# A recommendation tower with ten tables picked on TensorE: three groups of 4, 3 and 3 tables become two groups of five

## The edit

The ten picked tables stand in two groups of five instead of three groups of four, three and three. A one-hot has five rows of 256, each in a slot of 258, so that two elements stay free between rows; it is written from 1,280 ids that lie in one run. The ring has three buffers instead of four. A one-hot does not wait any more for the one-hot ahead of it to have finished. In phase 0 TensorE waits for each table by itself instead of for its group, and the splitting of the tables is placed otherwise between the one-hots. A group's products are kept in three banks of accumulators instead of two.

```diff
--- before.py
+++ after.py
@@ -21,7 +21,7 @@
 PAIRS = SLOTS * COLS // 2
 
 
-PICKED = [[(9, 4, 4)], [(1, 7, 3)], [(2, 9, 2), (23, 1, 1)]]
+PICKED = [[(1, 7, 3), (2, 9, 2)], [(9, 4, 4), (23, 1, 1)]]
 NK = len(PICKED)
 IN_GROUP = [[s + k * step for s, step, count in runs for k in range(count)] for runs in PICKED]
 PICKED_SLOTS = [s for x in IN_GROUP for s in x]
@@ -49,7 +49,9 @@
 RING = 3
 GT = P // 4
 M = 2 * COLS
-OH = 4
+OH = 3
+
+ROW = NS + 2
 
 
 CHUNKS = [range(0, 5), range(5, 11), range(11, 26)]
@@ -83,6 +85,7 @@
 
 
 
+GROUP_BANKS = 3
 FIRST_LAYER_BANK, H2_BANK, Y_BANK, PRODUCT_BANK = 0, 0, 1, 2
 
 
@@ -131,7 +134,7 @@
         ids_wide = sb("ids_wide", [P, NX, NS], F16)
         arrived = sb("arrived", [P, RING, NA, D], F32)
         cols = sb("cols", [P, TP, 2 * GT, SLOTS, 2], F32)
-        onehot = sb("onehot", [P, OH, WIDE, NS], F32R)
+        onehot = sb("onehot", [P, OH, WIDE, ROW], F32R)
         table = sb("table", [P, NX, 2, VQ * D], F32R)
         with nc.sbuf_tensor("raw_d", [P, 2, VQ * D], F32) as raw_d:
             pass
@@ -249,7 +252,7 @@
 
         def group_half(k, x):
 
-            return ps[:, 2 * k + x // 2, NS * (x % 2):NS * (x % 2) + NS]
+            return ps[:, GROUP_BANKS * k + x // 2, NS * (x % 2):NS * (x % 2) + NS]
 
         def h1_half(m):
             return ps[:, FIRST_LAYER_BANK + m // 2, NS * (m % 2):NS * (m % 2) + NS]
@@ -386,25 +389,25 @@
                     last = nc.tensor.matmul(ps[:, 5, g * P:(g + 1) * P], ident16[:], ident16[:], start=True, stop=True)
 
             def pick(n, k):
-                if n == 0:
-                    pe.wait_ge(s_lo, FIRST_OF[k] + len(IN_GROUP[k]))
-                elif k == 0:
+                if n > 0 and k == 0:
                     pe.wait_ge(s_h1_lo, M1 * (n - 1))
                     if n > 1:
                         pe.wait_ge(s_h2, n - 1)
                         pe.wait_ge(s_y, n - 1)
-                else:
-                    for q in (2 * k - 2, 2 * k - 1):
+                if n > 0:
+                    for q in ((0,), (1, 2, 3))[k]:
                         pe.wait_ge(s_prod[q % 2 == 0], quarters_done(TP * n - 1, q))
                 for q in range(VQ):
                     e = entry(n, k, q)
                     pe.wait_ge(s_onehot, e + 1)
                     for x in range(len(IN_GROUP[k])):
+                        if n == 0 and q == 0:
+                            pe.wait_ge(s_lo, FIRST_OF[k] + x + 1)
                         for part in (HI, LO):
 
                             last = nc.tensor.matmul(group_half(k, x),
                                                     table[0:VP, FIRST_OF[k] + x, part, q * D:(q + 1) * D],
-                                                    onehot[0:VP, e % OH, x, :],
+                                                    onehot[0:VP, e % OH, x, 0:NS],
                                                     start=(q == 0 and part == HI and x % 2 == 0),
                                                     stop=(q == VQ - 1 and part == LO), skip_group_check=True)
                     last.then_inc(s_eaten, 1)
@@ -487,7 +490,6 @@
                     pe.wait_ge(s_small, 32)
                 pick(n, 0)
                 pick(n, 1)
-                pick(n, 2)
                 turn(T0, 0)
                 turn(T0, 1)
                 if n > 0:
@@ -534,10 +536,7 @@
                     e = entry(n, k, q)
                     if e >= OH:
                         dve.wait_ge(s_eaten, e - OH + 1)
-
-                    if e > 0:
-                        dve.wait_ge(s_onehot, e)
-                    nc.vector.tensor_scalar(onehot[0:VP, e % OH, 0:count, :],
+                    nc.vector.tensor_scalar(onehot[0:VP, e % OH, 0:count, 0:NS],
                                             ids_wide[0:VP, FIRST_OF[k]:FIRST_OF[k] + count, :],
                                             vocab_f[0:VP, q:q + 1], None, ALU.is_equal).then_inc(s_onehot, 1)
 
@@ -590,19 +589,18 @@
             one_hot(0, 0, range(0, OH))
             split_piece(2)
             split_piece(3)
+            split_piece(4)
             for n in range(PHASES):
                 T0, T1 = TP * n, TP * n + 1
                 one_hot(n, 0, range(OH, VQ))
                 if n == 0:
-                    split_piece(4)
                     split_piece(5)
                     split_piece(6)
-                one_hot(n, 1, range(VQ))
-                if n == 0:
+                    one_hot(0, 1, range(0, 1))
                     split_piece(7)
                     split_piece(8)
                     split_piece(9)
-                one_hot(n, 2, range(VQ))
+                one_hot(n, 1, range(n == 0, VQ))
                 if n == 0:
                     split_piece(10)
                     split_piece(11)
@@ -634,8 +632,6 @@
                 empty_products(dve, copy, V, T1, 1)
                 if n > 0:
                     empty_results(n - 1)
-                if n + 1 < PHASES:
-                    one_hot(n + 1, 0, range(3, OH))
                 empty_products(dve, copy, V, T1, 3)
                 low_dense(n)
             low_pairs(PHASES - 1)
@@ -661,7 +657,7 @@
                 x = 0
                 for s0, step, count in PICKED[k]:
                     dst = cols[:, :, :, s0:s0 + (count - 1) * step + 1:step, :].rearrange("d t g x p -> d x (t g) p")
-                    src = ps[:, 2 * k:2 * k + 2, :].rearrange("d b (h g p) -> d (b h) g p", h=2, p=2)[:, x:x + count]
+                    src = ps[:, GROUP_BANKS * k:GROUP_BANKS * (k + 1), :].rearrange("d b (h g p) -> d (b h) g p", h=2, p=2)[:, x:x + count]
                     last = copy(dst, src)
                     x += count
                 last.then_inc(s_picked, 1)
@@ -715,21 +712,15 @@
             for n in range(PHASES):
                 T0, T1 = TP * n, TP * n + 1
                 if n == 0:
-                    split_piece(4)
-                    split_piece(5)
-                    split_piece(6)
+                    for i in range(5, NX):
+                        split_piece(i)
                 empty_picks(n, 0)
-                if n == 0:
-                    split_piece(7)
-                    split_piece(8)
-                    split_piece(9)
-                empty_picks(n, 1)
                 if n == 0:
                     split_piece(10)
                     split_piece(11)
                 if n > 0:
                     high_pairs(n - 1)
-                empty_picks(n, 2)
+                empty_picks(n, 1)
                 empty_batch(act, copy, S, T0, 0)
                 empty_batch(act, copy, S, T0, 2)
                 if n > 0:
```

## What the kernel has to compute

```python
e = jnp.stack([tbl_0[ids[:, 0]], tbl_1[ids[:, 1]], ..., tbl_25[ids[:, 25]]], axis=1)
combined = jnp.concatenate([dense[:, None, :], e], axis=1)           # 27 rows of 128 for each sample
interactions = jnp.einsum('bfd,bgd->bfg', combined, combined)        # dot products of all pairs
z = jnp.concatenate([dense, interactions[:, _TRIU_I, _TRIU_J]], axis=1)   # pairs with i < j
h = jnp.concatenate([z, dense], axis=1)
h = jnp.maximum(h @ W_top1 + b_top1, 0.0)                            # 607 -> 512
h = jnp.maximum(h @ W_top2 + b_top2, 0.0)                            # 512 -> 256
y = h @ W_top3                                                       # 256 -> 1
```

## Where the time went without the edit

| what | number |
|---|---|
| median of three runs | 401.84 us (401.37 to 402.16) |
| profiled execution: its own time, and its span | 401.99 us, 400.2 us |
| TensorE matmul, busy | 336.2 us (84%) |
| VectorE, busy | 216.0 us (54%), of it one-hots 130.3 us in 192 instructions |
| GpSimd, busy | 279.0 us (70%), of it gathers 278.2 us in 256 instructions, 1,087 ns each; idle before them 79.9 us, 77.7 us of it issue |
| ScalarE, busy | 109.6 us (27%) |
| one-hot of three tables (125x768) and of four (125x1024) | 635 ns and 766 ns |
| VectorE copy out of the accumulators, 128x384 and 128x512 | 559 ns and 694 ns |
| TensorE waiting for gathered rows | 12.8 us in 7 waits, 3.7 us the longest |
| end of the last gather, start of the last tile's turn on TensorE | 358.38 us, 361.16 us |

### Its profile

How to read it: one execution, slowest core, us unless ns; L and a number is a source line. 1 busy time by engine, 2 the same in 40 slices (tenths; PEclk the granted TensorE clock), 3 DMA queues, 4 the chain that set the end, 5 groups by cost and what they waited for, 6 DMA issues and landing times.

```text
span 400.2 us, 10136 instructions
## 1 busy us (share of the span) xinstructions
PE 336.2 (84%) x4266; PEld 327.0 (82%) x4266; DVE 216.0 (54%) x374; ACT 109.6 (27%) x216; POOL 279.0 (70%) x263
## 2 busy tenths in 40 slices
PE   3386589998999789999999599989999599999074
PEld 2386579998999789998999599988999599999064
DVE  2789649835684337835683347635783347633110
ACT  4541532223212321223222222233122231233011
POOL 5878777777777777777777778777877777770000
PEclk9999869999999989999999989999999989999668
DMA  8964353342334133333334223332333323211200
GB/s 232 261 164 120 101 178 116 84 125 67 93 95 121 55 94 93 75 117 94 91 74 123 70 73 103 83 104 91 93 79 112 93 58 95 64 54 44 61 10 1
DMA packets 42051, 38.65 MB, mean 97 GB/s; under 512 B 31188, under 2 KB 33364, under 8 KB 42006
## 3 DMA queue, kind: packets, MB, share of 16 engines
q1 hardware_dynamic: 32535, 21.05, 19.0%
q0 software_dynamic: 8192, 16.79, 15.4%
q10 hardware_dynamic: 1279, 0.16, 0.3%
HBM read 32.39 MB, written 5.59 MB: 95 GB/s over the span
## 4 chain that ended last, share of the span: by engine, by line
POOL 69%; issue 20%; PE 5%; DMA 2%; SPq 2%; DVE 0%; ACT 0%; POOLq 0%; ACTq 0%
POOL arrived L363 69%; PE ps L445 3%; SPq L275 1%; PE ps L438 1%; DMA ids_all<-in_ids_dram 1%; DMA arrived<-in_tbl_dram,ids_all 1%; DMA z_scratch<-prod 1%; SPq L267 1%; PE ps_tr L423 1%; PE ps L476 1%; DMA pairs_f<-z_scratch 0%; POOLq L116 0%; DVE h L563 0%; ACT h L679 0%; DVE prod L244 0%
## 5 line engine op out<-in xcount | busy, mean ns | idle before, releaser
L363 POOL DMA_INDIRECT arrived<-in_tbl_dram,ids_all x256 | 278.2, 1087 | 79.9 <-issue 77.7
L405 PE MATMUL ps<-onehot,table 125*128 125x256 f32 x1280 | 158.6, 287 | 13.2 <-DVE table L551 8.8
L405 PEld LDWEIGHTS ps<-onehot,table 125*128 125x128 f32 x1280 | 156.6, 195 | 14.1 <-DVE table L551 13.7
L540 DVE TENSOR_SCALAR onehot<-ids_wide,vocab_f 125x768 fp32r<-125x768 f16 (+1 forms) x192 | 130.3, 679 | 27.4 <-PE ps L405 12.1
L438 PE MATMUL ps<-cols 128*52 128x52 f32 x2048 | 56.4, 217 | 5.7 <-issue 4.4
L438 PEld LDWEIGHTS ps<-cols 128*52 128x52 f32 x2048 | 53.7, 132 | 8.8 <-issue 5.9
L237 DVE COPY cols<-ps_tr 128x384 f32<-128x384 f32 (+1 forms) x40 | 24.5, 613 | 65.0 <-PE ps_tr L423 64.8
L423 PE MATMUL ps_tr<-ident,arrived 128*128 128x128 f32 x272 | 41.6, 292 | 18.1 <-DMA arrived<-in_tbl_dram,ids_all 12.8
L445 PE MATMUL ps<-pairs_t,w 120*128 120x256 f32 (+1 forms) x288 | 42.5, 294 | 16.0 <-DVE pairs_t L558 16.0
L445 PEld LDWEIGHTS ps<-pairs_t,w 120*128 120x128 f32 (+1 forms) x288 | 38.3, 199 | 17.9 <-DVE pairs_t L558 17.9
L423 PEld LDWEIGHTS ps_tr<-ident,arrived 128*128 128x128 f32 x272 | 33.0, 149 | 20.1 <-DMA arrived<-in_tbl_dram,ids_all 13.6
(11 more groups left out here) (43 smaller groups left out, 94.2 us busy)
## 6 DMA issues: line engine op xcount, KB each, us to landing
z_scratch<-prod SPq DMA_DIRECT2D x64, 84.5 KB
ids_wide<-ids_scratch SPq DMA_DIRECT2D x7, 640.0 KB, 4.0
arrived<-in_tbl_dram,ids_all POOLq DMA_INDIRECT x256
raw_a<-in_tbl_dram SPq DMA_DIRECT2D x4, 448.0 KB
arrived<-in_r_dense_features_dram SPq DMA_DIRECT2D x16, 64.0 KB, 2.6
raw_b<-in_tbl_dram SPq DMA_DIRECT2D x2, 448.0 KB
raw_d<-in_tbl_dram SPq DMA_DIRECT2D x2, 448.0 KB
arrived<-in_tbl_dram SPq DMA_DIRECT2D x2, 448.0 KB
```

Of the source, the lines that this page charges most:

```text
L363: pool.indirect_dma_start(arrived[:, T % RING, a, :], None, tables[f], bass.IndirectOffsetOnAxis(ids_all[:, T, f:f + 1], 0)).then_inc(s_ro ...
L405: last = nc.tensor.matmul(group_half(k, x), table[0:VP, FIRST_OF[k] + x, part, q * D:(q + 1) * D], onehot[0:VP, e % OH, x, :], start=(q == ...
L540: nc.vector.tensor_scalar(onehot[0:VP, e % OH, 0:count, :], ids_wide[0:VP, FIRST_OF[k]:FIRST_OF[k] + count, :], vocab_f[0:VP, q:q + 1], No ...
```

## Timing with the edit

The edit cost 2.6% of the run time.

| what | before | after |
|---|---|---|
| median | 401.84 us (401.37 to 402.68, 5 runs) | 412.71 us (411.9 to 414.84, 5 runs) |
| profiled execution: own time, span | 401.99 us, 400.2 us | 414.84 us, 413.0 us |
| VectorE one-hots, busy | 130.3 us, 192 instructions | 189.1 us, 128 instructions |
| GpSimd gathers, mean of one | 1,087 ns | 990 ns |
| last gather starts | 358.68 us | 343.70 us |

The changed kernel takes 1.0259 times as long (95% interval 1.0231 to 1.0287): it is slower by 10.9 us. The profiled execution after is the slowest of its five, 2.1 us above the median, so sums worked out from the two traces (12.8 us of span) come out that much larger.

A forecast was written before the change was run, and what follows sets the result against it. The prediction took GpSimd and TensorE to bound the steady phases in turn, and TensorE, with VectorE pacing picks, after the change. Its terms, -3 + 2.5 + 1.3, near +0.8 less lost clock dips, gave no change: 401.6 us, range 397 to 407 us.

The forecast's parts named there:

- the balance: Whole kernel: steady phases save 3 us, phase 0 costs 2.5 and the last phase 1.3, near +0.8 us, so no change.
- the six steady phases: Steady phases between phase 0 and the last: each 43.4 us, 0.5 us less than the average, saving 3 us over six.
- One element a cycle, and free gathers: VectorE's one-hots drop to one element a cycle as source and destination divide unlike; GpSimd's gathers come near 0.94 us.
- With the gathers freed, TensorE bounds the phase and VectorE paces the pick: Steady phases: waits for gathered rows go; 13 one-hots at 1.40 us against 1.2 us matmuls end the pick 1.7 us later.
- The time from one one-hot to the next, put at 1.40 us: VectorE in picks: 1.13 us from a second 1,024-wide subtraction, plus 256 elements at the copies' 1.05 ns, make 1.40 us.
- the phase of 41.4 us: TensorE's steady phase, pick to pick, before the change; adding 2.0 us to it gave the forecast phase of 43.4 us.
- Phase 0: Start-up: 16 one-hots at 1.40 us replace 17.7 us, about 5 us more, idle VectorE hiding perhaps half: 2 to 3 us.
- The last phase and the tail: End of the kernel: the last phase pays 1.7 us and saves about 0.4 us of waiting, entered as +1.3 us.
- The way to slower: One-hots at 1.5 us, 1.3 us on seven picks, phase 0 at worst: 409 us, half 405; slower overall had chance 0.44.
- If the rate stays at two elements, GpSimd bounds as before: Alternative case for VectorE's one-hots: should they keep two elements a cycle, GpSimd's gathers would bound the kernel as before.

## Review

### Why the prediction missed: the balance was right in kind, its costs too small

**The main cause.** A one-hot of five tables now comes every 1.454 us, and TensorE eats it in 1.2 us. VectorE therefore paces every pick, and its long one-hots hold up phase 0. What was meant to be won was won (gathers fell from 1,087 to 990 ns on average, and 12.8 us of TensorE's waits for rows went), but it is less. With only three of the five rows compared, in the same layout, the kernel took 383.36 us against 403.31 us for the kernel before: picks of 19.15 us, phases of 41.03 us instead of 44.45 us, and the first steady pick, which is that of phase 1, at 64.02 us instead of 71.82 us (64.32 us before the change). So the whole loss hangs on the length of the one-hots, and not on the new groups: with the gaps taken out, which brings back two elements a cycle, the pick took 19.3 us too, and the first steady pick started at 62.96 us.

**Where the sum was off.** The forecast added up to about +0.8 us, and the traces show +12.8 us. Of the 12.0 us between them, 5.2 us lie in the six steady phases (forecast -3, measured +2.2), 5.0 us in phase 0 (+2.5, +7.5) and 1.8 us in the last phase with the tail (+1.3, +3.1).

**One element a cycle, and free gathers: right.** The prediction read from the unlike division of source (1,280 in one run) and destination (five rows with gaps) that VectorE would drop to one element a cycle, and gathers to 0.94 us. One-hots took 1.54 us, gathers in the picks 0.94 us. The Trainium skill, "VectorE: DVE Perf Modes", section "What auto-detection actually checks", asks for outermost dimensions that are both even or equal before the engine uses its second pair of ports; the trace agrees, with 1.54 us for 1,280 elements in five spaced rows against 0.89 us for the same 1,280 in rows that touch. The rate itself can be read from two lengths: with gaps, 1,280 and 768 ids took 1.54 and 1.01 us, about 1.0 ns for each further element; before, 1,024 and 768 took 766 and 635 ns, about 0.5 ns for each.

**With the gathers freed, TensorE bounds the phase and VectorE paces the pick: right.** TensorE waited 12.8 us for gathered rows before, and its waits after list none; in a pick VectorE wrote 13 one-hots without a break.

**The time from one one-hot to the next, put at 1.40 us: too small, and this is the step that failed in the steady phases.** It was built from subtractions and copies, and neither reads an operand of one number per partition. With a constant in that place the spacing was 1.393 us; with the operand it is 1.454 us. Thirteen times 0.06 us is 0.8 us of pick: 21.84 us instead of the 21 us forecast. A phase became 44.45 us, not 43.4 us; with the constant it took 43.49 us. The other 0.2 us is a misreading: the phase of 41.4 us that the forecast started from was read from a row that lacks the first matmul of its pick (159 of 160), and the whole phase was 41.60 us. The phases before averaged 44.08 us, not 43.9 us. The 3 us that six phases were to save became a loss of 2.2 us.

**Phase 0, put at 2 to 3 us: 7.5 us in the traces, and this is the second step that failed, nearly as large as the first.** The forecast added up VectorE's work until the picks are done, and that was right: the one-hots end at 44.8 us instead of 42.2 us. What it left out is what stands behind them in order: the load of the next phase's ids. VectorE's timeline, the last one-hots of phase 0 after and before, and the first one of phase 1 before:

```profile
34.43 10.36 DVE L539 TENSOR_SCALAR onehot<-ids_wide,vocab_f 125x1280 fp32r<-125x1280 f16 x7
...
36.43 5.76 DVE L540 TENSOR_SCALAR onehot<-ids_wide,vocab_f 125x768 fp32r<-125x768 f16 x8
...
56.68 0.75 DVE L540 TENSOR_SCALAR onehot<-ids_wide,vocab_f 125x1024 fp32r<-125x1024 f16 x1 [1.38 <-DMA ids_wide<-ids_scratch]
```

The chain of waits after, from that load on (start us, length us):

```profile
52.60 7.98 DMA ids_wide<-ids_scratch
...
60.61 1.55 DVE onehot L539
...
63.11 1.45 DVE onehot L539
...
65.17 1.45 DVE onehot L539
...
67.14 4.75 PE ps L441 x128
```

The load of the next phase's ids is issued behind the last weights, at 52.60 us instead of 50.74 us, and lands 7.98 us later instead of 5.94 us. VectorE does its work in order: the first one-hot of phase 1, which needs those ids, starts at 60.61 us instead of 56.68 us, and copies that TensorE needs stand behind it. Three one-hots of 1.54 us instead of 0.74 us then lie between those copies, and the pairs of the second tile start 6.05 us late. They take 4.75 us instead of 3.30 us: from 61 to 72 us the mean granted clock was 0.69 of full, in the same stretch before it was 1.00, so part of it ran at 1.2 GHz in place of 2.4, after TensorE had waited 3.94, 0.68 and 1.01 us. Loading the ids earlier gave back 3.0 us of the 7.5 us (410.55 us in all). With the constant the one-hots were 0.06 us shorter, and the first steady pick still started at 71.69 us, so the 0.06 us explain next to nothing of this loss. The long landing was no accident of one execution: with the constant the load, issued at 52.5 us, took 7.8 us too, but with the wait for the one-hot ahead put back, issued at 54.1 us, it took 5.3 us. Why it is longer in the one place than in the other stays open. The other 4.5 us went only with shorter one-hots: three rows in each gave back 7.8 us in all.

**The last phase and the tail, put at +1.3 us: 3.1 us.** The pick is 2.5 us longer there too, the wait for rows that goes gives back 0.4 us as forecast, and TensorE takes 0.95 us more from the last tile's turn to the end (39.99 us instead of 39.04 us), where rows of the last layers show slower matmuls. That stretch took 38.74 us with the ids loaded earlier and 40.07 us with the constant, so the 0.95 us is not shown to come from the change.

**The way to slower was named, and made too cheap.** The prediction priced it as one-hots at 1.5 us and phase 0 at its worse end, 3 us: 409 us in all and 405 us if half of it came. Its own terms add up to 411 us (401.6 us, 1.3 us on seven picks, 0.5 us in phase 0). Somewhat over half of it came on the spacing (1.454 us, 0.84 us of the 1.3 us on a pick), and phase 0 cost 7.5 us, two and a half times its worst figure.

**"If the rate stays at two elements, GpSimd bounds as before": not as before.** The prediction held that at the old rate GpSimd would bound as it had, at 401.84 us. With rows side by side and thus two elements a cycle, GpSimd did bound, but gathers beside the one-hots took 2.10 us instead of 1.15 us and the kernel 438.52 us. The gaps, seen alone, gain 26 us in the changed kernel.

### What to carry to other kernels

Taking a fast mode away from one engine to set another free pays only while the slowed engine still delivers faster than the next one eats: here the same layout took 383.36 us where three rows in a one-hot let TensorE set the pace, and 412.71 us where five did not. Compare the new spacing, with every operand that it fetches, with the consumer's time for one piece (1.454 us against 1.2 us), and do it before counting what the freed engine gains. Price a longer instruction also where it stands in line: in the start-up it pushed a load, which pushed a wait, which stood ahead of copies on an in-order engine. A spacing is best read from the same operation with the same kind of operands.

### What the runs showed of the hardware that was not expected

A gather beside two-element one-hots lasted as long as two of their periods, issue included. With one-hots 0.72 us apart it was 1.15 + 0.30 = 1.45 us, with one-hots 0.96 us apart 1.61 + 0.30 = 1.91 us, both in the kernel before, and with the changed kernel's rows side by side and one-hots 1.20 us apart 2.10 + 0.30 = 2.40 us. VectorE's and GpSimd's timelines in the second of these:

```profile
155.71 0.76 DVE L540 TENSOR_SCALAR onehot<-ids_wide,vocab_f 125x1024 fp32r<-125x1024 f16 x1 [0.20 <-PE ps L405]
156.66 0.76 DVE L540 TENSOR_SCALAR onehot<-ids_wide,vocab_f 125x1024 fp32r<-125x1024 f16 x1 [0.20 <-PE ps L405]
...
155.93 1.61 POOL L363 DMA_INDIRECT arrived<-in_tbl_dram,ids_all  x1 [0.30 <-issue]
```

VectorE stood idle for 0.20 us between one-hots in the second and for 0.31 us in the third, and the gathers were longer all the same: in these three stretches they followed the period of the one-hots, and not VectorE's idle time. The Trainium skill, "SBUF — State Buffer", section "Who interferes with whom", says that VectorE in a mode of two ports shares a port pair with GpSimd, and that whichever of the two issues first holds it for its whole instruction and blocks the other fully. The traces agree in so far as gathers stretch beside two-element one-hots and take 0.94 us beside one-element ones. That a gather needs two openings is a reading of the three periods, which no run tests.

The wait of a one-hot for the one ahead costs 0.20 us (1.654 us apart with it, 1.454 us without), more than the 0.08 us by which two of them overlap without it.
